# Decoder layer on one core: the cross steps of a joint stretch put together in twos, the row maxima in fours

## The edit

In the cross steps 0 to 19, scores and sums of an even step and of the next odd one are given neighbouring positions, ahead of the four `s_max` units that stood behind the one and the other. The order was: scores u+2, sums u, two units, scores u+3, sums u+1, two units. It is now: scores u+2, scores u+3, sums u, sums u+1, four units. Banks, buffers, instructions and their number stay. The last section has no `s_max` units, but its cross steps are put together in the same way.

```diff
     for u in range(-AHEAD, NXU - AHEAD):
-        put(u, "x_scores", u + AHEAD)
+        at_ = u if not 0 <= u < IN_PAIRS else 2 * (u // 2) - 0.2 + 0.01 * (u % 2)
+        put(at_, "x_scores", u + AHEAD)
         if u >= 0:
-            put(u, "x_sums", u)
+            put(at_ if at_ == u else at_ + 0.02, "x_sums", u)
...
+IN_PAIRS = 20
```

## What the kernel has to compute

```python
# self attention: x is (8, 512, 256), 16 heads
scores = jnp.einsum('bhqd,bhkd->bhqk', q, k) / SCALE
scores = jnp.where(causal_mask, jnp.float32(-1000000000000.0), scores)
probs = jax.nn.softmax(scores, axis=-1)          # needs the maximum of each row
attn = jnp.einsum('bhqk,bhkd->bhqd', probs, v)
...
# cross attention: ctx is (8, 1601, 192), 4 heads; keys are those of ctx and of the 512 latents
qn = rmsnorm(q, qn_g) * SCALE
kn = rmsnorm(k, kn_g)
attn = jnp.einsum('bhid,bhjd->bhij', qn, kn)
attn = jnp.where(full_mask[:, None, None, :], attn, -jnp.finfo(attn.dtype).max)
attn = jax.nn.softmax(attn, axis=-1)
out = jnp.einsum('bhij,bhjd->bhid', attn, v)
```

## Baseline

| | |
|---|---|
| time, median of 3 runs | 1991.86 us (1991.42 to 1993.33) |
| profiled execution | 1992.61 us, span 1990.9 us |
| mean granted TensorE clock | 0.955 of full speed |
| TensorE matmul busy | 1818.3 us (91%) |
| TensorE weight load busy | 1005.5 us (51%) |
| VectorE busy | 1129.7 us (57%) |
| ScalarE busy | 782.1 us (39%) |
| GpSimd busy | 391.0 us (20%) |
| adds of cross exponentials (L1160) | 240, 1217 ns each in the mean |
| row maxima (L1035) | 512 instructions, 219.8 us |

### Its profile

One profiled execution on the slowest core, in us unless ns is written; L12 is line 12 of the kernel. 1 busy time (PEld: TensorE's weight loads), 2 busy tenths in 40 slices (PEclk: granted clock), 3 DMA queues, 4 the chain that ended last, 5 costly groups with the idle time before them and its releaser, 6 DMA issues. The chain is left out here.

```text
span 1990.9 us, 29443 instructions
## 1 busy us (share of the span) xinstructions
PE 1818.3 (91%) x11426; PEld 1005.5 (51%) x11426; DVE 1129.7 (57%) x2408; ACT 782.1 (39%) x1210; POOL 391.0 (20%) x404
## 2 busy tenths in 40 slices
PE   3778999999999999999999999999999839999997
PEld 2336335534643554356335634653464426776866
DVE  6636874697579657856884697569645620201111
ACT  1033563455245525543553356345526403122030
POOL 1003201500330033004201500240033010322304
PEclk8779999999999999999999999999999859999999
DMA  7304001400140022004001500140000032332422
GB/s 256 76 12 131 2 2 44 131 1 2 44 131 2 22 78 76 2 22 140 14 2 35 139 1 2 32 131 2 1 19 1 12 127 81 74 91 63 99 55 32
DMA packets 101259, 108.70 MB, mean 55 GB/s; under 512 B 9111, under 2 KB 95969, under 8 KB 101128
## 3 DMA queue, kind: packets, MB, share of 16 engines
q1 hardware_dynamic: 87232, 87.07, 14.9%
q0 software_dynamic: 9984, 12.75, 3.6%
q10 hardware_dynamic: 3920, 7.19, 1.0%
HBM read 70.85 MB, written 38.34 MB: 55 GB/s over the span
## 5 line engine op out<-in xcount | busy, mean ns | idle before, releaser
L621 ACT ACTIVATE pr_x<-psum,key_bias,k_inv 128x512 f32<-128x512 f32 x416 | 299.9, 773 | 205.3 <-PE psum L884 204.8
L1160 DVE TENSOR_TENSOR xn_x<-xn_x,pr_x 128x1024 f32<-128x1024 f32 x240 | 292.1, 1217 | 32.4 <-ACT pr_x L621 29.9
L884 PE MATMUL psum<-qT,xk 64*64 64x512 f32 x2176 | 293.3, 611 | 2.0 <-DVE sumT_x L1165 1.6
L895 PE MATMUL psum<-pr_x,xv 64*64 64x512 f32 x2176 | 284.1, 592 | 0.0
L605 ACT ACTIVATE pr_s<-psum 128x512 f32<-128x512 f32 x320 | 174.1, 610 | 189.7 <-PE psum L747 102.8
L1035 DVE TENSOR_REDUCE nmax<-psum 128x1 f32<-128x512 f32 (+3 forms) x512 | 219.8, 485 | 35.8 <-PE psum L747 25.9
L1413 DVE TENSOR_TENSOR oe<-psum,b 128x512 f32<-128x512 f32 x24 | 16.6, 692 | 275.1 <-PE psum L1367 275.1
L1318 ACT ACTIVATE hT<-psum,b 128x384 f32<-128x384 f32 x128 | 74.4, 581 | 237.6 <-PE psum L1355 237.6
L1355 PE MATMUL psum<-xeT,w 128*128 128x384 f32 x512 | 166.6, 488 | 0.0
L1367 PE MATMUL psum<-w,hT 128*128 128x256 f32 x768 | 166.4, 379 | 0.0
L1367 PEld LDWEIGHTS psum<-w,hT 128*128 128x128 f32 x768 | 146.0, 190 | 20.7
(11 more groups left out here) (224 smaller groups left out, 2438.2 us busy)
## 6 DMA issues: line engine op xcount, KB each, us to landing
w<-in_L_ffn_w SPq DMA_DIRECT2D x16, 1024.0 KB, 9.8
parts<-pr_s SPq DMA_DIRECT2D x48, 256.0 KB, 4.1
q_stack<-parts SPq DMA_DIRECT2D x48, 256.0 KB, 4.7
k_stack<-parts SPq DMA_DIRECT2D x48, 256.0 KB, 4.8
cb<-in_ctx SPq DMA_DIRECT2D x8, 1152.0 KB
xe<-expert_in SPq DMA_DIRECT2D x8, 792.0 KB, 6.3
expert_in<-xn_x ACTq DMA_DIRECT2D x12, 512.0 KB, 8.8
xn_s<-in_x SPq DMA_DIRECT2D x8, 512.0 KB, 4.7
```

The costliest lines, as they stand in the source:

```text
L621: nc.scalar.activation(pr_x[:, (2 * i + hh) % NPX, :], SX(k - 2 + hh), ACT.Exp, bias=bias, scale=k_inv[:, j * XH + h:j * XH + h + 1]).then ...
L884: mm(dst[to:to + XD, :], xk[lo:lo + XD, hp, j * P + to:j * P + to + XD], qT[lo:lo + XD, hp, :], start=True, stop=True, tile_position=(lo, to),
L895: mm(SUMS[rt][to:to + XD, :], xv[lo:lo + XD, j, 2 * hp + hh, :], pr_x[lo:lo + XD, (2 * i + hh) % NPX, :], start=j == 0, stop=j == KT - 1, ...
L1160: V.tensor_tensor(added, both_heads(i - 1) if j == 1 else added, both_heads(i), ALU.add).then_inc(tiles_added.sem, 1)
```

## Forecast, written ahead of the run

TensorE and VectorE were both taken as full, with two banks making four products wait. A 2.40 us block replacing two of 0.77 us adds 0.86 us a pair, 70 pairs +60 us: 2052 us, range 2034 to 2072 us.

## On the chip

Run time went up by 3.2%.

The changed kernel takes 2057.06 us (median of 4 runs, 2041.95 to 2058.96), the kernel before 1991.64 us in the same comparison: 1.032 times the time (95% interval 1.0285 to 1.0358), 65 us slower. The profiled execution took 2056.7 us, its span is 2055.0 us, 64.1 us above the span before, and the mean granted clock is 0.953 (0.955 before).

What follows compares the result with a forecast made beforehand.

Steps and rivals of the forecast that it cites:

- The price of a pair: In each pair of cross steps: the block of four takes 2.40 us where two blocks of 0.77 us stood, +0.86 us.
- the block of four: Four maxima products in a row on TensorE, third and fourth waiting for the first and second maxima: 2.40 us.
- the first maximum: Start of the block on TensorE: 0.54 us from the first product to the first maximum.
- the handing over of the bank: Inside the block: 0.08 us until the freed bank is written, after 1.35 us for maxima of two units.
- the next scores: End of the block on TensorE: about 0.43 us until the next scores, an estimate.
- the cross work of two steps: Cross scores and sums ahead of the block: 3.76 us in a row on TensorE.
- a gain of 0.1 us: In each pair, fewer changes between the two kinds of products may give back 0.1 us; new waits may cost as much.
- The count: Seven sections with ten pairs each: 70 x 0.86 = +60 us.
- The prediction's way to a faster kernel: In the 70 pairs, products hidden behind maxima, VectorE alone pacing: 14 us less, 1978 us; chance of faster 0.03.
- Both full: Where the change acts, TensorE and VectorE are busy 20.00 and 19.24 of 20 us, at full granted clock.
- was to cost nothing: In the last section, which has no maxima, no change in time was expected.

## Afterwards

### Why the prediction was right

The main cause: four units of row maxima in a row ask for four PSUM banks, and this kernel has two for them. TensorE's third and fourth products wait for VectorE's maxima of the first and second, and VectorE had idled before, because the cross work ahead of the block is longer than its own (0.76 us of idle time in the pair measured). This costs 0.75 us in each pair of cross steps (5.95 us against 5.20 us) and 53 us in 70 pairs, of 65 us measured. It is shown from both sides: with the cross steps in turn as before and only the four maxima together, the kernel lost 59 us (2052.36 against 1993.54 us); with maxima cut to 32 columns, the whole reordering cost 13 us (1988.48 against 1975.06 us), and a pair of steps took 5.21 us, nearly as before.

**The price of a pair.** The prediction put the block of four at 2.40 us on TensorE, 0.86 us more than the two blocks that it replaced. It took 2.45 us in the pair measured: 0.54 us to the first maximum, as said; 1.47 us from there to the fourth product, where maxima of two units and the handing over of the bank had been put at 1.43 us; 0.44 us to the next scores, where 0.43 us had been estimated. (The 0.08 us for the handing over had been read at a product before which TensorE shows no idle time, so the row didn't show a wait for the bank; the sum was not hurt by it.) The gain elsewhere was a little larger than said: 3.60 us instead of 3.76 us for the cross work of two steps, with one change less between cross matmuls and maxima products (also 3.60 us with only the four maxima together and scores and sums in turn, so it isn't the pairing of the scores); a gain of 0.1 us had been allowed. The net is +0.75 us.

**The count.** 70 pairs was right for the joint sections: 70 x 0.86 = 60 us forecast, 70 x 0.75 = 53 us measured.

**No gain from VectorE.** The prediction's way to a faster kernel was that VectorE alone would pace the stretch and fill its gaps, to 1978 us. It fell: VectorE's idle time ahead of the maxima grew from 35.8 to 74.1 us. That VectorE was no limit is shown by the kernel before with maxima cut to 32 columns: VectorE was busy 12.29 of 20 us instead of about 19.2, and a joint section up to the copy of the maxima took 65.71 us instead of 65.78 us. "Both full" was a fair reading of busy times (20.00 and 19.24 of 20 us), but only TensorE set the pace.

**What the sum left out.** Steps 16 and 17 now form a pair, with the change of heads between them. In the trace after, the second's sums wait for the copy of the first's:

```profile
844.24 1.09 PE L897 MATMUL psum<-pr_x,xv 64*64 64x512 f32 x8 [1.62 <-DVE sumT_x L1167]
```

The same wait was 1.1 us in the kernel before, and that pair costs about 1.4 us more than before instead of 0.75 us, some 4 us in seven sections. Then the clock: in two of the seven sections it fell about 4 us behind that wait, and each of these sections took 3.3 us longer than the other five. Windows of such a section (the last column but two is the granted clock):

```profile
645.00:648.00 3.00, 2.27 (x16) 0.79 (x16) 1.44 (x4) 0.00 (x0) 0.00 (x0) 1.00 0.00 0
648.00:652.00 4.00, 3.85 (x23) 3.30 (x22) 1.32 (x5) 0.00 (x0) 0.00 (x0) 0.68 0.02 4
652.00:656.00 4.00, 4.00 (x22) 1.30 (x24) 3.36 (x4) 1.54 (x3) 0.00 (x0) 0.50 0.00 0
```

**The last section** was to cost nothing. It took 5.8 us more (103.7 against 97.9 us from the turned queries to the places of the routing), and most of that is clock:

```profile
1562.40:1572.00 9.60, 7.85 (x48) 3.08 (x46) 2.48 (x6) 3.34 (x7) 6.30 (x2) 0.82 0.00 0
...
1602.20:1612.00 9.80, 9.01 (x52) 4.83 (x56) 4.89 (x7) 2.54 (x5) 0.00 (x0) 0.65 0.00 0
```

9.60 x 0.18 + 9.80 x 0.35 = 5.2 us of clock are missing in these two windows, where the kernel before had 1.00. The first lies at the first steps of the section, the second at the change of heads, from the sums of step 17 into the pair of steps 18 and 19. Other orders show the same section, from the turned queries to the last sums. The first row is the changed kernel, the second the kernel with only the four maxima together, whose last section has the order from before, the third the kernel with maxima in twos, whose last section has TensorE's instructions in the changed order:

```profile
1562.40:1635.30 72.90, 69.56 (x586) 27.64 (x584) 43.10 (x41) 48.48 (x70) 10.77 (x2) 0.93 0.01 1
...
1559.10:1626.60 67.50, 64.38 (x586) 26.07 (x584) 43.10 (x41) 49.51 (x70) 10.75 (x2) 1.00 0.01 1
...
1554.00:1622.00 68.00, 64.63 (x586) 25.93 (x584) 43.15 (x41) 48.36 (x69) 10.72 (x2) 1.00 0.01 1
```

The changed order by itself costs about 0.5 us here (68.0 against 67.5 us), the clock the rest. With the changed order the clock fell in two of three traces (this one, and the one with maxima of 32 columns, which also took 72.9 us), with the old order in none of three. So the falls come with the pairing but not each time, and what decides it stays open.

Elsewhere in the joint sections the changed kernel lost less to the clock than the one before: from the copy of the maxima to the next turned queries it took 841.7 us in all, against 848.2 us, with 17.1 us of clock missing against 23.9 us. One of its four runs took 2041.95 us at a mean clock of 0.962, so a good part of what lies above the 57 us of the sections moves from run to run.

The steps add up: 57 + 7 + 6 - 6.5 = 63.5 us, of 64.1 us between the two spans. The forecast of 60 us and its range rested on the block alone, which was the larger part: 53 us. That the sum came within 5 us of the measured 65 us is in part luck, as some 4 us at the change of heads and the swings of the clock, which it held nothing for, made up for a block priced 0.11 us a pair too high.

### What to carry to other kernels

When two engines of about equal load share a ring of buffers, a group of equal steps that is longer than the ring can make the producer wait for the consumer within the group, and the consumer starve between groups, even if the two have exactly the work they had before. Here groups of four through two banks cost 0.75 us in 5.20 us and groups of two cost nothing or 0.08 us; with a consumer quick enough (maxima of 32 columns) groups of four cost nothing in the ordinary pairs either. Groups of three and rings of another length were not run. To price such a regrouping, lay out one period with the hand-over times of the trace (first result, n consumer steps, hand-over, rest); the busy times and the idle shares alone don't tell it. And look at what steps a grouping brings together at its borders: here one pair in ten straddled a change of accumulators, and with another order (scores and sums paired, maxima in twos behind each) that one pair and the clock behind it cost far more than all the others: 2040.0 us, and 2001.58 us with that pair left as before.

### What the runs showed of the hardware

TensorE's granted clock stayed at its upper level (2.4 GHz) through many short waits and fell behind some of the longer ones. The fours left TensorE idle 5.4 us of the 47.6 us of eight pairs, in two short waits a pair, and the clock stayed at 1.00 from 605 to 645 us. At the change of heads there is one longer wait in each joint section. This is how often the clock fell at its end or within 6 us behind it:

| order of the joint sections | wait | falls in seven sections |
|---|---|---|
| before the change | 1.1 us | 0 |
| before the change, maxima of 32 columns | 1.02 us | 0 |
| the changed order up to step 15 | 1.02 us | 0 |
| the changed order | 1.62 us | 2 |
| only the four maxima together | 1.62 us | 2 |
| the changed order, maxima of 32 columns | 1.62 us | 1 |
| cross steps paired, maxima in twos, up to step 15 | 2.07 us | 1 |
| cross steps paired, maxima in twos, up to step 19 | 2.48 to 2.55 us | 7 |

These are counts of one trace each. In the last row about 10 us at 0.50 followed in six of the sections and about 7 us in one, so that behind a wait of 2.5 us about 5 us of clock were missing, twice the wait itself. The length of the wait is not all that counts, as the 2.07 us show. What else differs between these orders, such as the adds and the weight loads around the wait, was not varied, and that the wait is the cause of the fall is not shown.

The Trainium skill, in "TensorE: Matmul & The Clock Gate", section "What's actually happening", describes the clock as gated by a monitor of how busy TensorE has recently been, with activity releasing the throttle. The falls behind the longest waits agree with it (2.49 us, then 0.50). The same page of the Trainium skill, in section "A second HAM failure mode: psum-queue depth-cycling", reports that short idles between groups of matmuls, while PSUM banks are cycled, can make the clock oscillate. Here such waits (0.52 and 0.21 us in each pair) did not: the granted clock is 1.00 throughout the stretch, and the loss in it is the waits themselves.
